# A merged rotation table, the input blocks dealt anew over the two transfer queues, and the first key product placed ahead of the first row block

## The chip, the cores and the metric

One Trainium2 chip, eight cores, each running the same program on its own four of the 32 sequences. The time is the device time of the slowest core in microseconds (us). Engines: PE is TensorE, DVE VectorE, ACT ScalarE, POOL GpSimd; SP and ACT also issue transfers ("queues" below). KB is 1024 bytes.

## The reference

Two layers over x of shape (32, 128, 128), with a context ctx of the same shape. Cut to its core:

```
x = x + attn0(layernorm(x), ctx)        # 16 heads of 8, rotary q and k, no mask
x = x + moe(layernorm(x))               # 8 experts, top 2, hidden 256
x = x + attn1(layernorm(x), ctx)        # rotary, window of 64 back, biases
x = x + bitlinear_ffn(layernorm(x))     # ternary weights, 8-bit rows
# attention: softmax(rope(q) . rope(k) / sqrt(8)) @ v, then an output product
```

## The kernel before, in words

Each core holds four sequences s = 0 to 3 of 128 rows; attention unit u = 4 * layer + s. The whole program is written out by hand: each engine has one list of calls that it runs in exactly that order (POOL from L583, PE from L940, ACT from L1132, DVE from L1442), and semaphores tie the lists. An engine whose next call waits does nothing else, whatever stands ready behind it.

**Inputs.** All weights, tables, x and ctx come in ten packs (PACKS, L89), each one transfer of 128 rows (one a partition), whose row length is its number of 4-byte words. SP issues a, b, d, f, g, i and then three bias rows (L419); ACT issues c, e, h, j (L971). In KB, with the row in bytes: a 128 (1024), b 320 (2560), c 260 (2080), d 160 (1280), e 320 (2560), f 212, g 1024 (8192), h 1024 (8192), i 512, j 834.5 (6676). Pack a has x of s = 0; b its context and the key weights; c the query weights, the query table, the head masks; d has x and context of s = 1; e has x and context of s = 2 and 3 and the value weights; j has everything of the second attention layer; f, g, h the output and expert weights.

**The first stretch.** For s = 0 DVE takes norm_stats (L1170), norm_moments and normalise, with norm_eps and inverse_std on POOL between (L462, L471); PE transposes the row block (turn_xn, L619) and ACT copies it out. project_k (L654) and project_q (L671) are products with the key and query weights, each in two halves (plain and partner columns). DVE multiplies them by the rotation table (rotate_k L1203, rotate_q L1224) and adds the halves (rotated_k L1212, rotated_q L1229). Rotation tables exist four times: for queries (with the factor 8**-0.5 in it) and for keys, in each layer. Keys, and later queries, are multiplied by a head mask into four masked copies: mask_keys_act on ACT (L1003) for u = 0 and 1, mask_keys and mask_queries on POOL else. scores (L721) are PE products of Q with the masked keys; maxima (L1235) on DVE reduces each of their two PSUM halves.

The DVE list begins: zero_values, norm_stats(0,0), norm_moments, normalise(0), rotate_k(0), rotated_k(0), rotate_q(0), norm_stats(0,1), rotated_q(0), norm_moments(0,1), rotate_k(1), norm_stats(0,2), rotated_k(1), norm_stats(0,3), norm_moments(0,2), normalise(1), maxima(0,0), normalise(2), maxima(0,1), rotate_q(1). norm_stats(0,1) waits for pack d and norm_stats(0,2) and (0,3) wait for pack e (L1161 to L1163). The PE list begins: ten warm products (keep_warm, L608, bf16 products with 512 columns whose result is dropped), turn_xn(0), eight warm, project_k(0), project_q(0), six warm, project_k(1) (waits for d), scores(0), three warm, turn_xn(1), project_k(2) (waits for e), one warm, turn_xn(2), project_q(1), project_v(0), project_q(2), turn_max(0), scores(1).

Of the kernel before, what the change touches and what calls it, by code (L numbers as in the profile page):

```python
# [10 lines left out]
ALU = mybir.AluOpType  # L11
# [4 lines left out]
B_ALL, S, D = 32, 128, 128  # L16
B = B_ALL // NCORES
H = 16
DH = D // H
# [13 lines left out]
ROWS = 4  # L33
PER_ROW = H // ROWS
# [55 lines left out]
    "a": (("x0", D), ("ident", 128)),  # L90
    "b": (("ctx0", S), ("wk0", 2 * D), ("ropek0", 2 * 128)),
    "c": (("wq0", 2 * D), ("ropeq0", 2 * 128), ("hmask", PER_ROW), ("pick", PER_ROW)),
    "d": (("x1", D), ("ctx1", S), ("identb", 64)),
# [4 lines left out]
    "i": (("fw1", F), ("fw2", FC * D)),  # L98
    "j": (("wk1", 2 * D), ("wq1", 2 * D), ("wv1", D), ("rope1", 4 * 128), ("mask", ROWS * 2 * 64), ("bq", 2), ("bk", 2),
          ("bv", 1)),  # L100
# [4 lines left out]
def build(nc, t, out):  # L105
    ctx = ExitStack()
    with ctx:
# [15 lines left out]
        def split(name, n):  # L123
            return packed(name).rearrange("p (a d) -> p a d", a=n)
# [3 lines left out]
        wq, wk, wv = [split("wq0", 2), split("wq1", 2)], [split("wk0", 2), split("wk1", 2)], [packed("wv0"), packed("wv1")]  # L128
        rope_q = [split("ropeq0", 2), split("rope1", 4)[:, 0:2, :]]
        rope_k = [split("ropek0", 2), split("rope1", 4)[:, 2:4, :]]  # L130
        ident, iota, hmask, picksmall, wg = (packed(name) for name in ("ident", "iota", "hmask", "pick", "wg"))
# [218 lines left out]
        def unseen(eng, s, v):  # L350

            new = v > reached.get((id(eng), s.name), 0)
            if new:
                reached[id(eng), s.name] = v
            return new
# [61 lines left out]
        @block.sync  # L417
        def _(sp):
            for p in "abdfgi":  # L419
                sp.dma_start(packs[p][:, :], t[f"pack_{p}"]).then_inc(loaded[p], 16)  # L420
            sp.dma_start(bo[:, :], t["bo"].broadcast_to([128, D])).then_inc(loaded_bo, 16)
            sp.dma_start(fb1[:, :], t["fb1"].broadcast_to([128, F])).then_inc(loaded_fbias, 16)
            sp.dma_start(fb2[:, :], t["fb2"].broadcast_to([128, D])).then_inc(loaded_fbias, 16)

            for s in range(B):
                sp.wait_ge(f_out, s + 1)
                sp.dma_start(out[:, s, :], yout[s][:, :]).then_inc(out_done, 16)
            sp.wait_ge(out_done, 16 * B)

        @block.gpsimd  # L430
        def _(pool):
# [10 lines left out]
            def constants(i):  # L442
                if i == 4:
                    if unseen(pool, v_zeroed, 1):
                        pool.wait_ge(v_zeroed, 1)
                if i == 5:
                    if unseen(pool, consts_set, ZEROS_SET):
                        pool.wait_ge(consts_set, ZEROS_SET)
                buffer, value = [(msplit[:, :, :].bitcast(F32), 0.0), (absmax[:, :, :], 1.0), (V[1][:, 0:2, :], 0.0), (V[1][:, 2:4, :], 0.0),
                                 (per_head[0][:, :, :, DH], 1.0), (per_head[1][:, :, :, DH], 1.0)][i]  # L450
                pool.memset(buffer, value).then_inc(consts_set, 1)
# [44 lines left out]
            def rotate_k1(j):  # L496
                L, first, n = KEYS[j]
                if unseen(pool, k_biased, layer1_run(j) + 1):
                    pool.wait_ge(k_biased, layer1_run(j) + 1)
                pool.tensor_tensor(ktmp[j][:, :, :].rearrange("p a (b t) -> p a b t", b=n),  # L500
                                   kbias[j][:, :, :].rearrange("p a (b t) -> p a b t", b=n),
                                   rope_k[L].unsqueeze(2).broadcast_to([128, 2, n, 128]), ALU.mult
                                   ).then_inc(k_turning, 1)
# [78 lines left out]

            constants_small(); constants(0); constants(1); constants(2); constants(3); norm_eps(0, 0)  # L583
            inverse_std(0, 0); constants(4); norm_eps(0, 1); inverse_std(0, 1); norm_eps(0, 2); inverse_std(0, 2)
            spread_pick(); mask_queries(0); mask_queries(1); mask_keys(2); norm_eps(0, 3); mask_keys(3)
# [13 lines left out]
        def _(pe):  # L599
# [58 lines left out]
            def project_q(u):  # L658
                L, _ = sequence(u)
                if u == 0:  # L660
                    if unseen(pe, loaded["c"], 16):
                        pe.wait_ge(loaded["c"], 16)
                if L == 1:
                    layer1_ready()
                for used, times in held_before(("q", u)):
                    if unseen(pe, used, times):
                        pe.wait_ge(used, times)
                if unseen(pe, xnT_sb, u + 1):
                    pe.wait_ge(xnT_sb, u + 1)
                for i in range(2):  # L670
                    mm = pe.matmul(bank("q", u)[:, i * 128:(i + 1) * 128], wq[L][:, i, :], xnT[u % 2][:, :],  # L671
                                   start=True, stop=True, skip_group_check=True)
                mm.then_inc(q_ps, 1)
# [265 lines left out]

            keep_warm(10, "xn", 0); turn_xn(0); keep_warm(8, "k", 0); project_k(0); project_q(0); keep_warm(6, "xn", 2); project_k(1)  # L940
            scores(0); keep_warm(3, "xn", 2); turn_xn(1); project_k(2); keep_warm(1, "xn", 2); turn_xn(2)
            project_q(1); project_v(0); project_q(2); turn_max(0); scores(1); scores_turned(0); scores(2)
# [26 lines left out]
        def _(act):  # L969
            def second_queue():  # L970
                for p in "cehj":  # L971
                    act.dma_start(packs[p][:, :], t[f"pack_{p}"]).then_inc(loaded[p], 16)
# [158 lines left out]

            first_table(); second_queue(); xnT_out(0); mask_keys_act(0); xnT_out(1); mask_keys_act(1); xnT_out(2)  # L1132
            v_out(0); mT_out(0); exps(0, 0); exps(0, 1); xnT_out(3); mT_out(1); oT_out(0); exps(1, 0); exps(1, 1)
# [21 lines left out]
        def _(dve):  # L1155
            def zero_values():
                dve.memset(V[0][:, :, :], 0.0).then_inc(v_zeroed, 1)

# [38 lines left out]
            def rotate_k(j):  # L1197
                L, first, n = KEYS[j]
                if unseen(dve, k_ps, j + 1):
                    dve.wait_ge(k_ps, j + 1)  # L1200
                if unseen(dve, loaded["bj"[L]], 16):
                    dve.wait_ge(loaded["bj"[L]], 16)
                dve.tensor_tensor(ktmp[j][:, :, :].rearrange("p a (b t) -> p a b t", b=n),  # L1203
                                  bank("k", j)[:, 0:2 * n * 128].rearrange("p (a b t) -> p a b t", a=2, b=n),
                                  rope_k[L].unsqueeze(2).broadcast_to([128, 2, n, 128]), ALU.mult
                                  ).then_inc(k_turning, 1)
# [8 lines left out]
            def rotate_q(u):  # L1215
                L, _ = sequence(u)
                if L == 0 and unseen(dve, q_ps, u + 1):
                    dve.wait_ge(q_ps, u + 1)
                if L == 1 and unseen(dve, q_biased, u - B + 1):
                    dve.wait_ge(q_biased, u - B + 1)  # L1220
                if unseen(dve, loaded["cj"[L]], 16):
                    dve.wait_ge(loaded["cj"[L]], 16)
                both = qbias[u % 2][:, :, :] if L else bank("q", u)[:, 0:256].rearrange("p (a t) -> p a t", a=2)
                dve.tensor_tensor(qtmp[u % 2][:, :, :], both, rope_q[L], ALU.mult).then_inc(q_turning, 1)  # L1224

# [215 lines left out]

            zero_values(); norm_stats(0, 0); norm_moments(0, 0); normalise(0); rotate_k(0); rotated_k(0)  # L1442
            rotate_q(0); norm_stats(0, 1); rotated_q(0); norm_moments(0, 1); rotate_k(1); norm_stats(0, 2)
# [33 lines left out]
def constants():  # L1477
# [14 lines left out]
    rope = []  # L1492
    for L, f in enumerate(freqs):
        ang = pos[:, None] * f.astype(np.float32)[None, :]
        c, s = np.cos(ang), np.sin(ang)
        j = np.arange(DH)
        pair, second = (j // 2, j % 2) if L == 0 else (j % (DH // 2), j // (DH // 2))
        cc, ss = c[:, pair].T, (s[:, pair] * np.where(second, 1.0, -1.0)).T
        q_scale = np.float32(DH ** -0.5)
        tables = np.stack([cc * q_scale, ss * q_scale, cc, ss], 0)  # L1500
        rope.append(np.tile(tables, (1, H, 1)).transpose(1, 0, 2))
    out["rope"] = np.stack(rope, 1).astype(np.float32)
    p = np.arange(128)
    out["hmask"] = ((p[:, None] // DH) % PER_ROW == np.arange(PER_ROW)[None, :]).astype(np.float32)
    row = (p % 32)[:, None]
# [68 lines left out]
```

## Time and profile before

| | us |
|---|---|
| three runs of the kernel before | 112.36, 112.67, 113.62 (median 112.67) |
| the profiled execution | 111.53 |
| its span on the slowest core, core 6 | 109.3 |
| spans of cores 0 to 7 | 109.1, 108.3, 108.3, 109.3, 108.6, 108.9, 109.3, 109.0 |
| busy on core 6 | PE 99.7, DVE 72.0, ACT 59.8, POOL 51.2 |

The span runs from the first to the last instruction of a core, and 111.53 - 109.3 = 2.2 us of the execution's time lie around it. PE's busy time includes the warm products at the start. Times in the rows below are us from the start of the span of the core named.

### The profile page before, as it was taken

Reading aid. Unit: us, or ns where it says so; the run is one execution under the profiler, and the core shown is the slowest. Engines: PE = TensorE matmul, PEld = TensorE weight load, DVE = VectorE, ACT = ScalarE, POOL = GpSimd, SP = SyncE. Lnnn points to the kernel's source line nnn. Section 1 sums busy time; section 2 is a strip of 40 time slices with the busy share of each in tenths; the row PEclk is TensorE's granted clock in tenths of the full one; section 3 lists DMA queues with packets and bytes.
Section 4 is the critical chain, followed back from the end, with each engine's and each line's share of the span. In section 5 each row is a group of like instructions: output and inputs, shape, how many; then the busy total and the mean of one; then the engine's idle time right before and its main releaser. Section 6 shows DMA issues by size and latency. Waiting matters only on the chain.

```text
span 109.3 us, 2921 instructions; the slowest of 8 cores (108.3 to 109.3 us)
## 1 busy us (share of the span) xinstructions
PE 99.7 (91%) x1104; PEld 69.7 (64%) x1104; DVE 72.0 (66%) x245; ACT 59.8 (55%) x149; POOL 51.2 (47%) x101
## 2 busy tenths in 40 slices
PE   6998995898999999999999999999889989799771
PEld 2264582474786889979999986595446537433440
DVE  5415999765962425529573868998975427999871
ACT  5004354465579483364466563281287388598970
POOL 8600768104704262968941448930999004362000
PEclk9999999999999999999999999999999999999997
DMA  3999999700000000000000000000000000000012
GB/s 59 196 248 315 297 325 301 191 19 6 0 0 0 6 3 3 0 6 0 0 0 0 0 6 0 0 3 6 0 0 6 0 6 0 0 3 0 0 30 72
DMA packets 2462, 5.75 MB, mean 53 GB/s; under 512 B 272, under 2 KB 1424, under 8 KB 2192
## 3 DMA queue, kind: packets, MB, share of 16 engines
q1 hardware_dynamic: 1872, 3.07, 9.9%
q10 hardware_dynamic: 576, 2.50, 8.1%
q8 instruction: 9, 0.15, 0.5%
q14 instruction: 5, 0.04, 0.1%
HBM read 5.30 MB, written 0.26 MB: 51 GB/s over the span
## 4 chain that ended last, share of the span: by engine, by line
PE 47%; DVE 15%; issue 9%; ACT 9%; POOL 8%; DMA 8%; SPq 1%; DVEq 0%; ACTq 0%; POOLq 0%
PE PS L869 12%; PE PS L884 11%; DMA pack_d<-in_pack_d 8%; DVE nmax L1235 6%; PE PS L721 4%; PE PS L780 4%; PE PS L753 3%; POOL Qmasked L492 3%; ACT hact L1113 2%; ACT P L1044 2%; PE PS L654 2%; POOL fw1q L539 1%; PE PS L855 1%; POOL fw2q L539 1%; DVE pack_e L1342 1%
## 5 line engine op out<-in xcount | busy, mean ns | idle before, releaser
L1235 DVE TENSOR_REDUCE nmax<-PS 128x8 f32<-128x1024 f32 x16 | 19.1, 1219 | 3.9 <-PE PS L721 3.8
L1085 ACT ACTIVATE hid<-PS,pack_f 128x128 f32<-128x128 f32 (+1 forms) x48 | 16.4, 401 | 8.7 <-PE PS L869 8.4
L1044 ACT ACTIVATE P<-PS 128x1024 f32<-128x1024 f32 x16 | 15.9, 1027 | 5.4 <-PE PS L761 5.4
L462 POOL TENSOR_SCALAR var_eps<-moments 128x1 f32<-128x1 f32 x16 | 3.6, 227 | 28.5 <-DVE moments L1175 28.4
L869 PE MATMUL PS<-xgT,pack_g 128*128 128x128 f32 (+1 forms) x96 | 16.7, 312 | 0.0
L884 PE MATMUL PS<-pack_h,hid 128*128 128x128 f32 x128 | 16.7, 276 | 0.0
L884 PEld LDWEIGHTS PS<-pack_h,hid 128*128 128x128 f32 x128 | 15.6, 192 | 0.2
L869 PEld LDWEIGHTS PS<-xgT,pack_g 128*128 128x128 f32 x96 | 13.8, 191 | 0.8
L721 PE MATMUL PS<-Kmasked,Q 32*128 32x512 f32 x64 | 9.1, 639 | 1.9 <-DVE nmax L1235 1.5
L608 PE MATMUL PS<-warm 128*128 128x512 bf16 x28 | 9.0, 469 | 1.0 <-POOL warm L435 1.0
L471 POOL TENSOR_TENSOR rstd<-var_eps,minus_half 128x1 f32<-128x1 f32 x16 | 9.0, 568 | 0.6
L753 PE MATMUL PS<-Qmasked,K 32*128 32x512 f32 x64 | 9.0, 632 | 0.1
L492 POOL TENSOR_TENSOR Qmasked<-Q,pack_c 128x512 f32<-128x512 f32 x8 | 8.2, 1040 | 1.0 <-DVE Q L1229 1.0
L780 PE MATMUL PS<-P,V 128*32 128x128 f32 x256 | 8.4, 276 | 0.0
L987 ACT COPY xnT<-PS 128x128 f32<-128x128 f32 x8 | 2.1, 261 | 9.3 <-PE PS L619 9.2
L780 PEld LDWEIGHTS PS<-P,V 128*32 128x32 f32 x256 | 6.4, 109 | 1.1 <-issue 0.3
L1342 DVE SCALAR_TENSOR_TENSOR pack_e<-PS,comb,pack_e 128x128 f32<-128x128 f32 x16 | 5.5, 346 | 2.1 <-PE PS L884 1.7
L608 PEld LDWEIGHTS PS<-warm 128*128 128x128 bf16 x28 | 3.0, 115 | 5.3 <-issue 3.0
L481 POOL TENSOR_TENSOR Kmasked<-K,pack_c 128x512 f32<-128x512 f32 x6 | 6.2, 1039 | 0.4 <-DVE K L1212 0.4
L500 POOL TENSOR_TENSOR ktmp<-kbias,pack_j 128x512 f32<-128x512 f32 x2 | 2.5, 1270 | 6.5 <-ACT kbias L1011 6.5
L1342 DVE SCALAR_TENSOR_TENSOR pack_a<-PS,comb,pack_a 128x128 f32<-128x128 f32 x8 | 2.7, 344 | 4.2 <-PE PS L884 4.0
L761 PEld LDWEIGHTS PS<-mT,pick 32*128 32x128 bf16 x128 | 2.8, 93 | 4.3 <-issue 4.3
(175 smaller groups left out, 192.3 us busy)
## 6 DMA issues: line engine op xcount, KB each, us to landing
pack_h<-in_pack_h ACTq DMA_DIRECT2D x1, 1024.0 KB, 12.0
pack_g<-in_pack_g SPq DMA_DIRECT2D x1, 1024.0 KB, 18.2
pack_j<-in_pack_j ACTq DMA_DIRECT2D x1, 834.5 KB, 18.1
pack_i<-in_pack_i SPq DMA_DIRECT2D x1, 512.0 KB, 18.4
pack_b<-in_pack_b SPq DMA_DIRECT2D x1, 320.0 KB, 6.0
pack_e<-in_pack_e ACTq DMA_DIRECT2D x1, 320.0 KB, 8.2
pack_c<-in_pack_c ACTq DMA_DIRECT2D x1, 260.0 KB, 4.9
fb<-in_fb SPq DMA_DIRECT2D x1, 256.0 KB, 16.7
```

The source lines that it names most:

```text
L471: pool.tensor_tensor(rstd[:, ln, s:s + 1], var_eps[:, ln, s:s + 1], minus_half[:, :], ALU.pow).then_inc(rstd_ready[ln], 1)
L492: pool.tensor_tensor(Q4[u % 4][:, :, :], Q[u][:, :].unsqueeze(1).broadcast_to([128, PER_ROW, 128]), hmask.unsqueeze(2).broadcast_to([128, ...
L608: pe.matmul(bank(*use)[:, 0:512], warm[:, :], warm[:, :].unsqueeze(1).broadcast_to([128, 4, 128]), start=True, stop=True)
L721: mm = pe.matmul(into[r], Q[u][row_group(r), :], K4[u][row_group(r), :, :], start=(L == 0), stop=True, skip_group_check=True)
L753: pe.matmul(into[r], K[L][row_group(r), s, :], Q4[u % 4][row_group(r), :, :], start=(L == 0), stop=False, skip_group_check=True)
L780: mm = pe.matmul(bank("o", u)[32 * i:32 * i + 32, 128 * p:128 * p + 128], V[L][:, s, first:first + 32], P[u % 4][:, h, :], start=(a == 0), ...
L869: mm = pe.matmul(bank("hid", g, e)[:, c * n * 128:(c + 1) * n * 128], w1[:, e, c * 128:(c + 1) * 128], xgT[g][:, :, :], start=True, stop=T ...
L884: mm = pe.matmul(bank("y", g, e)[:, b * 128:(b + 1) * 128], hid[expert(g, e) % HID_BUFFERS][:, c, b, :], w2[:, e, c, :], start=(c == 0), s ...
L1044: act.activation(P[u % 4][:, 8 * p:8 * p + 8, :], bank("turned", u, p).rearrange("p (h q) -> p h q", h=8), ACT.Exp).then_inc(exp_ready, 1)
L1085: act.activation(hid[expert(g, e) % HID_BUFFERS][:, c, 0:n, :], bank("hid", g, e)[:, c * n * 128:(c + 1) * n * 128].rearrange("p (b q) -> ...
L1235: dve.tensor_reduce(nmax[:, u, 8 * p:8 * p + 8], bank("max", u, p).rearrange("p (h k) -> p h k", h=8), AX.X, ALU.max, negate=True).then_in ...
L1342: dve.scalar_tensor_tensor(x, bank("y", g, e)[:, b * 128:(b + 1) * 128], comb[:, first + b, e:e + 1], x, ALU.mult, ALU.add).then_inc(m_y_a ...
```

## The change

1. The layout of the packs: one rotation table for each layer (unscaled) instead of two; the factor 8**-0.5 moves into the head mask. The table of layer 0 moves from b and c into c, the query weights leave c for a pack of their own, q. Row bytes after: a 1024, b 1536, c 1056, q 1024, d, e, f, g, h, i as before, j 5652. In KB: b 192, c 132, q 128, j 706.5.
2. The queues: SP issues a, c, d, e, f, g, i; ACT issues b, q, then the first table activation, then j, h.
3. PE's list: six warm, project_k(0), three warm, turn_xn(0), two warm, project_q(0), two warm, project_k(1), two warm, scores(0), and on as before.
4. DVE zeroes V of layer 0 in two memsets, the last quarter after rotated_k(0); POOL moves one memset (constants(3)) behind inverse_std(0,0).

```diff
@@ -88,15 +88,16 @@
 PACKS = {
     "a": (("x0", D), ("ident", 128)),
-    "b": (("ctx0", S), ("wk0", 2 * D), ("ropek0", 2 * 128)),
-    "c": (("wq0", 2 * D), ("ropeq0", 2 * 128), ("hmask", PER_ROW), ("pick", PER_ROW)),
+    "b": (("ctx0", S), ("wk0", 2 * D)),
+    "c": (("rope0", 2 * 128), ("hmask", PER_ROW), ("pick", PER_ROW)),
+    "q": (("wq0", 2 * D),),
     "d": (("x1", D), ("ctx1", S), ("identb", 64)),
...
     "g": (("w1", E * HID),),
     "h": (("w2", E * NCH * D),),
     "i": (("fw1", F), ("fw2", FC * D)),
-    "j": (("wk1", 2 * D), ("wq1", 2 * D), ("wv1", D), ("rope1", 4 * 128), ("mask", ROWS * 2 * 64), ("bq", 2), ("bk", 2),
+    "j": (("wk1", 2 * D), ("wq1", 2 * D), ("wv1", D), ("rope1", 2 * 128), ("mask", ROWS * 2 * 64), ("bq", 2), ("bk", 2),
           ("bv", 1)),
 }
...
@@ -126,8 +127,7 @@
         X = [packed(f"x{s}") for s in range(B)]
         ctxT = [packed(f"ctx{s}") for s in range(B)]
...
-        rope_q = [split("ropeq0", 2), split("rope1", 4)[:, 0:2, :]]
-        rope_k = [split("ropek0", 2), split("rope1", 4)[:, 2:4, :]]
+        rope = [split("rope0", 2), split("rope1", 2)]
...
         identb = packed("identb").bitcast(BF16)
@@ -416,7 +416,7 @@
         @block.sync
         def _(sp):
-            for p in "abdfgi":
+            for p in "acdefgi":
...
@@ -441,8 +441,8 @@
             def constants(i):
                 if i == 4:
-                    if unseen(pool, v_zeroed, 1):
-                        pool.wait_ge(v_zeroed, 1)
+                    if unseen(pool, v_zeroed, 2):
+                        pool.wait_ge(v_zeroed, 2)
                 if i == 5:
                     if unseen(pool, consts_set, ZEROS_SET):
                         pool.wait_ge(consts_set, ZEROS_SET)
@@ -499,7 +499,7 @@
...
-                                   rope_k[L].unsqueeze(2).broadcast_to([128, 2, n, 128]), ALU.mult
+                                   rope[L].unsqueeze(2).broadcast_to([128, 2, n, 128]), ALU.mult
                                    ).then_inc(k_turning, 1)
             def rotated_k1(j):
@@ -580,8 +580,8 @@
                     pool.wait_ge(loaded_fbias, FBIAS_LOADS)
...
-            constants_small(); constants(0); constants(1); constants(2); constants(3); norm_eps(0, 0)
-            inverse_std(0, 0); constants(4); norm_eps(0, 1); inverse_std(0, 1); norm_eps(0, 2); inverse_std(0, 2)
+            constants_small(); constants(0); constants(1); constants(2); norm_eps(0, 0)
+            inverse_std(0, 0); constants(3); constants(4); norm_eps(0, 1); inverse_std(0, 1); norm_eps(0, 2); inverse_std(0, 2)
...
@@ -658,8 +658,8 @@
             def project_q(u):
                 L, _ = sequence(u)
                 if u == 0:
-                    if unseen(pe, loaded["c"], 16):
-                        pe.wait_ge(loaded["c"], 16)
+                    if unseen(pe, loaded["q"], 16):
+                        pe.wait_ge(loaded["q"], 16)
                 if L == 1:
                     layer1_ready()
                 for used, times in held_before(("q", u)):
@@ -937,8 +937,8 @@
                                    stop=(c == FC - 1))
                 mm.then_inc(f_y_ps, 1)
-            keep_warm(10, "xn", 0); turn_xn(0); keep_warm(8, "k", 0); project_k(0); project_q(0); keep_warm(6, "xn", 2); project_k(1)
-            scores(0); keep_warm(3, "xn", 2); turn_xn(1); project_k(2); keep_warm(1, "xn", 2); turn_xn(2)
+            keep_warm(6, "xn", 0); project_k(0); keep_warm(3, "xn", 0); turn_xn(0); keep_warm(2, "q", 0); project_q(0)
+            keep_warm(2, "xn", 2); project_k(1); keep_warm(2, "xn", 2); scores(0); keep_warm(3, "xn", 2); turn_xn(1); project_k(2); keep_warm(1, "xn", 2); turn_xn(2)
...
@@ -967,8 +967,8 @@
         @block.scalar
         def _(act):
-            def second_queue():
-                for p in "cehj":
+            def second_queue(those):
+                for p in those:
...
             def first_table():
@@ -1129,7 +1129,7 @@
...
-            first_table(); second_queue(); xnT_out(0); mask_keys_act(0); xnT_out(1); mask_keys_act(1); xnT_out(2)
+            second_queue("bq"); first_table(); second_queue("jh"); xnT_out(0); mask_keys_act(0); xnT_out(1); mask_keys_act(1); xnT_out(2)
...
@@ -1153,8 +1153,8 @@
         @block.vector
         def _(dve):
-            def zero_values():
-                dve.memset(V[0][:, :, :], 0.0).then_inc(v_zeroed, 1)
+            def zero_values(first, n):
+                dve.memset(V[0][:, first:first + n, :], 0.0).then_inc(v_zeroed, 1)
             def norm_stats(ln, s):
                 if ln == 0:
@@ -1198,11 +1198,11 @@
                 L, first, n = KEYS[j]
                 if unseen(dve, k_ps, j + 1):
                     dve.wait_ge(k_ps, j + 1)
-                if unseen(dve, loaded["bj"[L]], 16):
-                    dve.wait_ge(loaded["bj"[L]], 16)
+                if unseen(dve, loaded["cj"[L]], 16):
+                    dve.wait_ge(loaded["cj"[L]], 16)
...
-                                  rope_k[L].unsqueeze(2).broadcast_to([128, 2, n, 128]), ALU.mult
+                                  rope[L].unsqueeze(2).broadcast_to([128, 2, n, 128]), ALU.mult
                                   ).then_inc(k_turning, 1)
             def rotated_k(j):
@@ -1221,7 +1221,7 @@
                 if unseen(dve, loaded["cj"[L]], 16):
                     dve.wait_ge(loaded["cj"[L]], 16)
...
-                dve.tensor_tensor(qtmp[u % 2][:, :, :], both, rope_q[L], ALU.mult).then_inc(q_turning, 1)
+                dve.tensor_tensor(qtmp[u % 2][:, :, :], both, rope[L], ALU.mult).then_inc(q_turning, 1)
             def rotated_q(u):
                 if unseen(dve, q_turning, u + 1):
@@ -1439,7 +1439,7 @@
...
-            zero_values(); norm_stats(0, 0); norm_moments(0, 0); normalise(0); rotate_k(0); rotated_k(0)
+            zero_values(0, 3); norm_stats(0, 0); norm_moments(0, 0); normalise(0); rotate_k(0); rotated_k(0); zero_values(3, 1)
...
@@ -1496,12 +1496,11 @@
         j = np.arange(DH)
...
-        q_scale = np.float32(DH ** -0.5)
-        tables = np.stack([cc * q_scale, ss * q_scale, cc, ss], 0)
+        tables = np.stack([cc, ss], 0)
...
     out["rope"] = np.stack(rope, 1).astype(np.float32)
     p = np.arange(128)
-    out["hmask"] = ((p[:, None] // DH) % PER_ROW == np.arange(PER_ROW)[None, :]).astype(np.float32)
+    out["hmask"] = ((p[:, None] // DH) % PER_ROW == np.arange(PER_ROW)[None, :]).astype(np.float32) * np.float32(DH ** -0.5)
     row = (p % 32)[:, None]
     heads = np.arange(PER_ROW)[None, :]
...
@@ -1543,7 +1542,7 @@
...
         "fw1": [a["L1_ffn_W1"].T],
...
-        "ropeq0": [consts["rope"][:, 0, 0:2]], "ropek0": [consts["rope"][:, 0, 2:4]], "rope1": [consts["rope"][:, 1]],
+        "rope0": [consts["rope"][:, 0]], "rope1": [consts["rope"][:, 1]],
...
     }
     arrays = {
```

## Rows read from the trace of the kernel before

**Rows 1.** Spans and granted clock of two cores, before.
```profile
core 1: 108.3 us, clock 0.994
...
core 6: 109.3 us, clock 0.993
```
**Rows 2.** The chain that ended last, core 6: start us, us, what.
```profile
1.64 8.40 DMA pack_d<-in_pack_d
...
10.08 0.72 PE PS L654 x4
```
**Rows 3.** The timeline of DVE, core 6: start us, us, instruction.
```profile
1.23 1.82 DVE L1157 MEMSET V<- 128x2112 f32 x1 [1.23 <-PEq L1567]
...
11.17 0.28 DVE L1170 BATCH_NORM_STATS2 stats<-pack_e 128x6 f32<-128x128 f32 x1
...
12.08 1.22 DVE L1235 TENSOR_REDUCE nmax<-PS 128x8 f32<-128x1024 f32 x1
```
**Rows 4.** The timeline of DVE on core 1, the same two instructions.
```profile
10.03 0.28 DVE L1170 BATCH_NORM_STATS2 stats<-pack_e 128x6 f32<-128x128 f32 x1
...
10.94 1.22 DVE L1235 TENSOR_REDUCE nmax<-PS 128x8 f32<-128x1024 f32 x1
```
**Rows 5.** The timeline of the two queues, core 6: when each transfer was issued.
```profile
0.73 0.38 SPq L420 DMA_DIRECT2D pack_a<-in_pack_a  x1
1.10 0.40 ACTq L972 DMA_DIRECT2D pack_c<-in_pack_c  x1
1.16 0.43 SPq L420 DMA_DIRECT2D pack_b<-in_pack_b  x1
1.54 0.45 ACTq L972 DMA_DIRECT2D pack_e<-in_pack_e  x1
1.64 0.42 SPq L420 DMA_DIRECT2D pack_d<-in_pack_d  x1
2.02 0.45 ACTq L972 DMA_DIRECT2D pack_h<-in_pack_h  x1
2.10 0.43 SPq L420 DMA_DIRECT2D pack_f<-in_pack_f  x1
```
**Rows 6.** The transfers, core 6: KB each, us from issue to landing.
```profile
pack_h<-in_pack_h ACTq DMA_DIRECT2D x1, 1024.0 KB, 12.0
...
pack_b<-in_pack_b SPq DMA_DIRECT2D x1, 320.0 KB, 6.0
pack_e<-in_pack_e ACTq DMA_DIRECT2D x1, 320.0 KB, 8.2
pack_c<-in_pack_c ACTq DMA_DIRECT2D x1, 260.0 KB, 4.9
...
pack_f<-in_pack_f SPq DMA_DIRECT2D x1, 212.0 KB, 12.1
pack_d<-in_pack_d SPq DMA_DIRECT2D x1, 160.0 KB, 8.4
pack_a<-in_pack_a SPq DMA_DIRECT2D x1, 128.0 KB, 2.6
```
**Rows 7.** The transfers on core 1, the same columns.
```profile
pack_b<-in_pack_b SPq DMA_DIRECT2D x1, 320.0 KB, 4.8
...
pack_f<-in_pack_f SPq DMA_DIRECT2D x1, 212.0 KB, 10.6
pack_d<-in_pack_d SPq DMA_DIRECT2D x1, 160.0 KB, 6.5
```
**Rows 8.** The timeline of PE, core 6.
```profile
2.66 2.75 PE L608 MATMUL PS<-warm 128*128 128x512 bf16 x6
...
5.54 1.89 PE L608 MATMUL PS<-warm 128*128 128x512 bf16 x8
...
10.72 1.14 PE L721 MATMUL PS<-Kmasked,Q 32*128 32x512 f32 x8
...
19.40 1.14 PE L721 MATMUL PS<-Kmasked,Q 32*128 32x512 f32 x8 [1.46 <-DVE nmax L1235]
```

## The prediction

> **What bounds the kernel now.** I read the spans of the cores first, then the chain that ended last, then the timelines of the first 20 us and the transfers. The chain begins with one long piece, a transfer: from 1.64 to 10.04 us the end of the kernel waits for pack d [rows 2]. Then project_k(1) runs, DVE turns the keys, and at 11.17 it takes norm_stats(0,2), at 12.08 the first maxima [rows 3]. From there on DVE and PE hand the work to each other in fixed order. Whether a delay here reaches the end can be read from the cores of this same execution. On core 1 pack d landed at 1.64 + 6.5 = 8.1 [rows 5, 7], norm_stats(0,2) ran at 10.03 and the first maxima at 10.94 [rows 4], 1.14 us ahead of core 6; its span is 1.0 us shorter [rows 1]. So nine tenths or more of a shift at the first maxima arrive at the end, and I count it whole.
>
> What decides the stretch is therefore when packs d and e land. Landing is issue plus duration [rows 5, 6]: a 0.73 + 2.6 = 3.33; c 6.0; b 7.16; e 9.74; d 10.04; h 14.0; f 14.2. Two things are to be seen. Transfers land in pairs, one of each queue: c with b, e with d, h with f. The last pair is the telling one: f has 212 KB and h 1024 KB, they were issued within 0.1 us of each other, and they land within 0.2 us of each other. A queue does not get its share in bytes; a row of one queue seems to go beside a row of the other, whatever their lengths (every pack has 128 rows), and a short transfer is slowed to the pace of the long one beside it. And the rates: between a and the pair c, b 580 KB in 3.83 us, 151 KB a us; then 480 KB in 2.88 us, 167; then 1236 KB in 4.16 us, 297. Long rows move bytes better. On core 1 [rows 7] the last two are 480 / 2.17 = 221 and 1236 / 4.57 = 270.
>
> **The change, the transfers.** SP now has a, c, d, e, f; ACT has b, q, j, h. Before, ACT's first issue was at 1.10 since first_table stood ahead of it; SP's first was at 0.73 [rows 5]. With b ahead of first_table, both queues start at about 0.73, j follows at about 1.6 to 2.0, while b and q are still under way, so neither queue runs dry. The pairs become a with b (320 KB), c with q (260), d with j (866.5), e with h (1344). Pack e, which stood second on ACT beside d, now stands fourth on SP beside the longest rows there are.
> - a and b: 3.33 + 192 / 151 = 4.6. c and q: 260 / 151 = 1.7, so 6.3.
> - d and j, at 290 KB a us (between core 6's 297 and core 1's 270, nearer to the first): 3.0, so d lands at 9.3, 0.7 us ahead of before.
> - e and h: 1344 / 290 = 4.6, so e lands at 13.9, 4.2 us behind before.
>
> Why is that not hidden? norm_stats(0,2) waits for e and stands on DVE ahead of rotated_k(1), normalise(1), maxima(0,0) and maxima(0,1); its place is not changed. Queued behind it is all of DVE's work, and for that wait PE's turn_xn(1), ACT's masked keys of u = 1, and POOL's norm_eps(0,2). project_k(2) on PE waits for e too. The instruction moves from 11.17 [rows 3] to 13.9: +2.8 us. On core 1 (a taken as on core 6, short rows at 221, long ones at 270) e lands at 3.33 + 452 / 221 + 2210.5 / 270 = 13.6 against 10.03 [rows 4], +3.5, to a span of 111.8; core 6 comes to 109.3 + 2.8 = 112.1 and stays the slowest.
>
> The bounds. Below: short rows at 221 KB a us, long ones at 297: 3.33 + 452 / 221 + 2210.5 / 297 = 12.8, +1.6. Above: if a short transfer costs by being one, c and b took 3.83, so b, c and q take 5.75 and the rest goes at 270: 3.33 + 5.75 + 8.19 = 17.3, +6.1. I take 13.9, since the pair rates are the nearest rows; the sum can be off by one such pair's difference.
>
> A rule of the Trainium skill bears on it (DMA: Bandwidth & Descriptors, "Queues, rings and completion order"): each engine of the transfers takes turns between the queues, and drains a whole packet of some 9 to 17 descriptors from one before it switches. With 8 rows of a pack on each engine that would be one whole transfer in turn. By it the order would be a, b, c, q, d, j, e, h, and e would not have to wait for h; the trace agrees in that the queues alternate, and speaks against it in f and h landing together [rows 5, 6]. What it would make of the time is the second rival.
>
> **The other parts, and what covers them.** All of these lie ahead of e's landing, which is why I cost them at nothing. The merged table changes no instruction's size; 512 words a row less are read (128 KB for each layer), and no later stage of the chain waits for a transfer. The memset of 1.82 us [rows 3] is split, 1.37 ahead of the first row block and 0.46 behind rotated_k(0); the first part ends at 2.6, before a lands. On PE, project_k(0) at 4.6 takes about 0.6, three warm products 0.7 to 1.4, turn_xn(0) then at about 6.3, project_q(0) at about 7.3, so Q's product is ready at about 8, ahead of d at 9.3. project_k(1) (0.72 in rows 2) now has two warm products between it and scores(0), 1.89 / 8 = 0.24 each [rows 8]: scores(0) starts at 9.3 + 0.7 + 0.5 = 10.5 and ends at 11.7, where before it was 10.72 to 11.86. If e were early this would cost up to 0.5 us against a start right behind the product; so far maxima(0,0) stood 2.0 us behind d's landing, by DVE's own queue, and half of that cover would remain. Should the first warm products stay at the slow pace (2.75 / 6 = 0.46 [rows 8]) past b's wait, PE's list is some 2 us later, scores(0) ends at 13.7, still before the maxima at 14.8.
>
> The sum: the profiled execution 111.5 + 2.8 = 114.3. That execution is 1.1 us below the median of the runs shown, 112.67, and the measured time is compared with such runs: 112.67 + 2.8 = 115.4.
>
> **The rivals.**
> 1. The clock falls. PE ends scores(0) and three warm products at 12.4 and waits for xn of s = 1 until about 14.9, 2.5 us; the longest wait shown in this stretch is 1.46 us, and the products behind it ran at the full pace [rows 8]. If products ran at 1.2 instead of 2.4 GHz behind the wait, as the first warm products did, the 8 products of a scores call take about 2.2 instead of 1.14 us and the stretch up to the third scores call about 2 us more: 117.4. For it: the gap is 1 us longer than any shown here. Against it: the warm products before it. 12 in 100.
> 2. Whole transfers in turn. e lands when a, b, c, q, d, j and e are in, 1766.5 KB; between 1188 KB at 10.04 and 2424 KB at 14.2 that is 12.0, so +0.8: 113.5. For it: the strict alternation of landings, c before b, e before d. Against it: h before f would have left 0.7 us between them. 10 in 100.
> 3. The queues share by bytes. e ends SP's first 740 KB when ACT has had as much: 1480 KB, 11.0; norm_stats(0,2) stays at 11.0 to 11.2, the time at 112.5. Against it: f's 820 KB of SP's would have landed far ahead of h's 1604 of ACT's. 9 in 100.
> 4. The other side: short rows get past long ones, so that the six input packs (a, b, c, q, d, e, 1060 KB) are in before j and h take much. Then e lands at 7.16 + 352 / 167 = 9.3 with d ahead of it, norm_stats(0,2) runs 1.9 us earlier than before, and the time is 110.8, faster by 1.7%. It decides if e lands before 10.0, that is, if DVE waits at project_k(1) and not at e. For it: the first four packs are small and both queues start at 0.73. Against it: f beside h again. 11 in 100.
>
> **How the numbers follow.** The forecast, 115.4, has 58 in 100, with a range of its own of 114.2 to 117.7 (+1.6 to +5, the upper bound cut since the pair rates would all have to be wrong). A measurement of this kernel can tell about 1% from no change. Slower by over 1%: the forecast and rival 1, 70 in 100. Within 1%: rivals 2 and 3, 19. Faster by over 1%: rival 4, 11. The range 112.4 to 117.8 leaves out rival 4, a part of rival 3 and the upper bound.
>
> **What would show it.** In the changed profile: b issued at about 0.7; a and b, c and q, d and j, e and h landing in pairs; e at 13 to 15 us on the slowest core and d at about 9; DVE idle before norm_stats(0,2) for some 3 us, released by pack e; the chain that ended last going through pack e and no longer d; the first maxima at about 14.8 and everything behind it later by the same amount. The forecast is wrong if e lands before 12 us, if DVE is not idle ahead of L1170, or if the later stages take back what the first has lost.

## The result, and the profile after

The changed kernel took 117.95 us (median of four runs, 116.55 to 118.55) where the kernel before took 112.52 in the same comparison: ratio 1.0424, 95% interval 1.0296 to 1.0552. Medians here are over all runs of a kernel, ratios over its fast ones alone, which leaves out a run that lies over 1.5% above the fastest. The forecast was 115.4 us with a range of 112.4 to 117.8. The median lies 0.15 us above that range; by the ratio, 112.67 * 1.0424 = 117.4, the change lies inside it. The direction and the wait were foreseen, about half of the size was not. The profiled execution, the shortest of the four, took 116.55 us, with these spans:

```profile
core 4: 112.6 us, clock 1.000
core 5: 114.4 us, clock 0.970
...
core 7: 112.7 us, clock 1.000
```

The spans differ with the clock: cores 4 and 7, the only ones at 1.000, end first. The transfers on core 5, the slowest (KB, us from issue to landing), answer to [rows 6]:

```profile
pack_h<-in_pack_h ACTq DMA_DIRECT2D x1, 1024.0 KB, 12.9
...
pack_j<-in_pack_j ACTq DMA_DIRECT2D x1, 706.5 KB, 9.0
...
pack_e<-in_pack_e SPq DMA_DIRECT2D x1, 320.0 KB, 11.3
pack_f<-in_pack_f SPq DMA_DIRECT2D x1, 212.0 KB, 12.8
...
pack_d<-in_pack_d SPq DMA_DIRECT2D x1, 160.0 KB, 6.4
```

With the times of issue (d 1.63, j 1.70, e 2.10, h 2.12, f 2.57), d landed at 8.0, j at 10.7, e at 13.4, h at 15.0 and f at 15.4. What that did to DVE and PE is in the timeline of core 5, which answers to [rows 3, 8]:

```profile
10.23 0.82 PE L608 MATMUL PS<-warm 128*128 128x512 bf16 x3
13.47 0.29 DVE L1170 BATCH_NORM_STATS2 stats<-pack_e 128x6 f32<-128x128 f32 x1 [4.21 <-DMA pack_e<-in_pack_e]
...
14.38 1.22 DVE L1235 TENSOR_REDUCE nmax<-PS 128x8 f32<-128x1024 f32 x1
14.52 0.48 PE L619 MATMUL PS<-pack_a,xn 128*128 128x128 f32 x1 [3.47 <-DVE xn L1180]
...
14.79 1.92 PE L654 MATMUL PS<-pack_e,pack_b 128*128 128x128 f32 x8
...
15.77 1.22 DVE L1235 TENSOR_REDUCE nmax<-PS 128x8 f32<-128x1024 f32 x1
...
24.03 1.14 PE L721 MATMUL PS<-Kmasked,Q 32*128 32x512 f32 x8 [1.45 <-DVE nmax L1235]
```

In brackets stands the engine's idle time ahead of an instruction and what ended it. DVE waited 4.21 us for pack e, with the first scores done over 3 us before, and the first maxima started at 14.38 instead of 12.08 [rows 3]. PE waited 3.47 us behind it, and came back at half its pace. The windows of PE on core 5 show it. Behind each window stand its length and PE's busy time with the number of its instructions, then the granted clock as a share of full speed, the transfers' busy share and GB/s:

```profile
12.00:14.00 2.00, 0.00 (x0) 0.75 1.04 300
14.00:16.00 2.00, 1.48 (x7) 0.50 1.00 334
16.00:18.00 2.00, 2.00 (x11) 0.50 1.03 284
18.00:20.00 2.00, 2.00 (x12) 0.54 0.57 124
```

0.50 is the lower of the two levels, 1.2 GHz instead of 2.4. PE was idle from 11.05 to 14.52; the clock fell inside this gap, at 13.0, and came back at about 19.8. The eight matmuls of project_k(2) took 1.92 us, where before, on core 6, they took 1.06. From the start of the second maxima to the third scores it was 24.03 - 15.77 = 8.26 us; before, on core 6, 19.40 - 13.47 = 5.93. So up to the third scores core 5 lost 4.6 us, 2.3 by the late pack and 2.3 by the clock, and the sum of what comes later neither gives back nor adds: the last output block starts 4.6 us later too (111.63 against 107.00). The other half us of the span lies behind it, where the last transfer runs. The lines of core 6 before:

```profile
12.56 1.06 PE L654 MATMUL PS<-pack_e,pack_b 128*128 128x128 f32 x8
...
13.47 1.22 DVE L1235 TENSOR_REDUCE nmax<-PS 128x8 f32<-128x1024 f32 x1
...
107.00 0.35 DVE L1439 SCALAR_TENSOR_TENSOR yout<-PS,outscale,xb 128x128 f32<-128x128 f32 x1 [0.60 <-PE PS L936]
```

and the last output block of core 5 after:

```profile
111.63 0.35 DVE L1439 SCALAR_TENSOR_TENSOR yout<-PS,outscale,xb 128x128 f32<-128x128 f32 x1 [0.60 <-PE PS L936]
```

The same stretch, from the second maxima to the third scores, took 7.1 to 7.4 us on the other five cores whose clock fell, so the clock cost them 1.2 to 1.5 us, and 5.93 on cores 4 and 7. The chain that ended last says in one line what stood in its place of pack d [rows 2]:

```profile
2.10 11.34 DMA pack_e<-in_pack_e
14.52 0.48 PE PS L619
15.00 1.71 PE PS L654 x8
```

The profile's page also says what the transfers moved, in GB/s for each fortieth of the span (2.7 us before, 2.9 after). Here is that line for core 6 before, then for core 5 of the changed kernel:

```profile
GB/s 59 196 248 315 297 325 301 191 19 6 0 0 0 6 3 3 0 6 0 0 0 0 0 6 0 0 3 6 0 0 6 0 6 0 0 3 0 0 30 72
...
GB/s 62 224 240 308 305 311 178 128 14 0 3 6 0 0 6 3 3 0 0 6 0 0 0 0 6 0 3 0 6 0 6 0 6 0 0 3 0 0 28 70
```

The rate before does not wait for the long rows to reach some 300 GB/s: it was 304 from 7.16 to 10.04 us, while only e and d landed, and 303 from there to 14.2. What landed in a stretch is therefore not what moved in it; rows of packs that land later were already under way. This matters for the prediction's rates, below.

### The profile page after: what moved, and what is told of

It reads as the page before. It is cut to its first block, busy times and chain, and to the rows that moved or that the text cites. A ratio compares the mean times of both kernels' runs of the same rounds, so it can differ in the third digit from the quotient of the medians.

```text
span 114.4 us, 2904 instructions; the slowest of 8 cores (112.6 to 114.4 us)
## 1 busy us (share of the span) xinstructions
PE 101.1 (88%) x1095; PEld 71.3 (62%) x1095; DVE 72.6 (63%) x246; ACT 59.9 (52%) x149; POOL 51.3 (45%) x101
## 3 DMA queue, kind: packets, MB, share of 16 engines
q1 hardware_dynamic: 2016, 3.20, 10.2%
## 4 chain that ended last, share of the span: by engine, by line
PE 50%; DVE 11%; DMA 10%; ACT 9%; issue 9%; POOL 8%; SPq 1%; DVEq 0%; ACTq 0%; POOLq 0%
PE PS L869 11%; PE PS L884 11%; DMA pack_e<-in_pack_e 10%; PE PS L721 5%; DVE nmax L1235 4%; PE PS L780 4%; PE PS L753 3%; POOL Qmasked L492 3%; PE PS L654 2%; ACT hact L1113 2%; PE PS L685 2%; PE PS L671 2%; ACT P L1044 2%; POOL fw1q L539 1%; PE PS L855 1%
## 5 line engine op out<-in xcount | busy, mean ns | idle before, releaser
L608 PE MATMUL PS<-warm 128*128 128x512 bf16 x19 | 7.4, 506 | 1.0 <-POOL warm L435 1.0
L619 PE MATMUL PS<-pack_a,xn 128*128 128x128 f32 x8 | 2.5, 336 | 3.6 <-DVE xn L1180 3.5
## 6 DMA issues: line engine op xcount, KB each, us to landing
pack_j<-in_pack_j ACTq DMA_DIRECT2D x1, 706.5 KB, 9.0
```

Of the source, the lines that this page charges most:

```text
L608: pe.matmul(bank(*use)[:, 0:512], warm[:, :], warm[:, :].unsqueeze(1).broadcast_to([128, 4, 128]), start=True, stop=True)
```

## The experiments

The eleven kernels below ran on three chips, four, four and three on each. The ratio is to the kernel before on the same chip, whose median was 111.7 to 111.8 us; ratios from different chips are compared with that caution. Where the edit is to the changed kernel, the diff is against it.

**Pack e back beside d (e_on_act).**

```diff
-            for p in "acdefgi":
+            for p in "acdfgi":
-            ... first_table(); second_queue("jh")
+            ... first_table(); second_queue("ejh")
```

> The changed kernel with pack e moved from SP's fourth place to ACT's third, ahead of j and h (SP: a, c, d, f, g, i; ACT: b, q, e, j, h). My theory (what is lost is the wait of norm_stats(0,2) for a pack e that goes beside h): d and e form a pair of 480 KB behind 580 KB, so both land at 8 to 9.5 us, DVE no longer idles ahead of norm_stats(0,2), the first maxima start at 10.2 to 11.2 us instead of 14.4, the clock stays at its upper level, and the time is 111.0 to 112.0, below the kernel before. Rival (the new order of the PE list, the split memset or the merged table cost the time themselves): pack e lands early and the time stays at 115 or more.

Measured: 112.69 us, ratio 1.0075 (1.0052 to 1.0098). Moving one transfer takes back most of the 4 to 5%. On core 6, the slowest, e landed at 1.71 + 6.3 = 8.0, DVE did not wait for it, and the clock held. The rival falls: neither list nor table holds the bulk. But the gain that I expected beside it did not come: the time is above the kernel before, not below it. The first maxima started at 11.96 on core 6 (10.25 to 11.51 on the others), where I had expected 10.2 to 11.2, and the second 2.14 us after the first instead of 1.39. The next experiments ask for these two.

**j and h swapped (h_before_j).**

```diff
-            ... second_queue("jh")
+            ... second_queue("hj")
```

> The changed kernel with j and h swapped on ACT (b, q, h, j). Row beside row: d now goes beside h (1024 + 160 KB) and e beside j (706.5 + 320 KB); e still lands when all of a, b, c, q, d, e, h, j are in, at about 13.5 to 14.5 us, with d 0.5 to 1 us later than in the changed kernel, and the time stays within 1% of it. Rival (whole transfers in turn): e then has to wait for h but not for j, 2084 KB instead of 1766 KB, and would land about 1.1 us later than in the changed kernel, and d not later at all. Rival (queues share by bytes): neither d nor e moves.

Measured: 115.58 us, ratio 1.0360 (1.0318 to 1.0401). On core 1, the slowest, norm_stats(0,2) ran at 13.31, released by pack e; over the eight cores it ran at 12.6 to 13.9, in the changed kernel at 13.3 to 14.6. d lands later than in the changed kernel on most cores: where DVE waited for it, norm_stats(0,1) ran at 10.1 to 11.1 on five cores, in the changed kernel at 8.1 to 9.4 on all. So d is slowed by the length of what goes beside it, and e does not wait a microsecond longer for h. Both rivals fall as they were put: whole transfers in turn (e later, d not) and shares by bytes (neither moves). Row beside row has the directions right and not the sizes: on six cores d landed 0.7 to 2.7 us later, where 0.5 to 1 was expected, and norm_stats(0,2) came some 0.7 us earlier and not at the same time; why is not shown. The time is 0.6 to 1.2 points of ratio below the changed kernel's (1.0424, 1.0476), about the 1% that I had allowed.

**More warm products in the gap (more_warm).**

```diff
-            ... scores(0); keep_warm(3, "xn", 2); turn_xn(1); ...
+            ... scores(0); keep_warm(15, "xn", 2); turn_xn(1); ...
```

> The changed kernel with 15 warm products behind scores(0) instead of 3. Theory (half of what is lost is the clock, which falls in PE's wait for pack e): with PE idle for only 1 us or so the granted clock stays at the upper level on all cores, the third scores call starts 5.9 us after the second maxima as before (8.3 in the slowest core of the changed kernel), pack e lands where it did, and the time falls by 1.3 to 2.3 us, to 115.7 to 116.6. Rival (the late pack is the whole loss, the clock is hidden under DVE's work): the time stays at 117.9.

Measured: 114.99 us, ratio 1.0266 (1.0230 to 1.0302). On core 4, the slowest, the pack is as late as in the changed kernel, and the clock holds:

```profile
11.41 3.41 PE L608 MATMUL PS<-warm 128*128 128x512 bf16 x15
14.03 0.29 DVE L1170 BATCH_NORM_STATS2 stats<-pack_e 128x6 f32<-128x128 f32 x1 [3.59 <-DMA pack_e<-in_pack_e]
...
16.33 1.21 DVE L1235 TENSOR_REDUCE nmax<-PS 128x8 f32<-128x1024 f32 x1
...
22.25 1.14 PE L721 MATMUL PS<-Kmasked,Q 32*128 32x512 f32 x8 [1.46 <-DVE nmax L1235]
```

From the second maxima to the third scores it is 5.92 us again, and PE's wait for xn of s = 1 is 1.44 us at most on any core. Twelve products whose result nobody reads save about 2% (1.0266 against 1.0476 of the next run, on another chip), more than the 1.3 to 2.3 us that I had expected below 117.9. What is left, 2.7% or 3.0 us, is near the forecast's 2.8; in these runs it is the late pack with all else of the change. They do not keep the clock in every execution: in one of the four (117.89 us) core 0 was at 0.970 and 3.7 us longer than any other core, at 115.7.

**The changed kernel again (after_again)**, unchanged, beside later versions.

> The changed kernel itself, beside the versions of it that were run later, on their chip. If the versions are to be compared with it, it should be at 1.035 to 1.05 of the kernel before, that is 115.7 to 117.4 where before is 111.8; pack e at 13 to 14.5 us, and the clock falls behind it on some cores.

Measured: 117.3 us, ratio 1.0476 (1.0433 to 1.0518). Its eight cores split as the first ones did: core 5, at a clock of 1.000, 111.4 us; core 7, at 0.970, 115.2.

**e and h swapped in the kernel before (before_h_e).**

```diff
-                for p in "cehj":
+                for p in "chej":
```

> The kernel before with e and h swapped on ACT (c, h, e, j), nothing else. It makes pack e late by itself: c with b, h with d, e with f, so e lands near 14 us and d at about 12.5 to 13.5. Theory (the lateness of the packs is the cause, not the rest of the change): norm_stats(0,2) at 14 to 14.6 instead of 11.2, the time at 115.4 if the clock holds and 117 to 118 if it falls in PE's wait. Rival (something else in the change costs the time): the kernel before keeps 112.5 to 113.5.

Measured: 115.62 us, ratio 1.0345 (1.0315 to 1.0375). Nothing but the order of two transfers, and 3.9 us are lost. This version makes d late as well as e, and DVE waited mostly for d: 1.5 to 2.8 us on the eight cores, against at most 1.2 for e. On core 5, the slowest (span 113.2), d landed at 12.3, norm_stats(0,2) ran at 13.77 without a wait for e, and the first scores ran at half pace (2.09 us instead of 1.14) after PE had waited 2.17 us for d. So it shows that a late pack beside h costs this much in the old lists too; how much of it is e alone it does not show.

**The two tables alone (layout_only):** the kernel before with the merged tables; b without its table, the one table in c beside the query weights, j shorter.

> The kernel before with the merged rotation tables alone: b shrinks from 320 to 192 KB, j from 834.5 to 706.5 KB, c has the query weights and the one table; queues, lists and memsets as before. Theory (pack d is the wait that sets the first scores, and lands when a, c, b, e, d are in): 128 KB less ahead of d at 151 to 167 KB a us, d lands 0.5 to 0.8 us earlier, the time falls by 0.4 to 0.8 us, to 111.0 to 111.4 where before is 111.7. Rival (the landing goes by the number of rows, not by bytes): no move.

Measured: 111.55 us, ratio 0.9981 (0.9968 to 0.9994). The merged table is worth 0.2 us, not 0.4 to 0.8. Averaged over the eight cores, d landed 0.4 us earlier than before (8.6 against 9.0) and b 0.35 (6.2 against 6.5), though on core 5, the slowest, b landed at 1.16 + 6.1 = 7.3 in both kernels. Neither gain reached the first scores. On core 5 d was in at 1.64 + 6.8 = 8.4, but project_k(0) started only at 7.95, behind eight warm products (5.50, 2.60 us, partly at the slow pace), with b in since 7.3; the keys' turning started at 8.59, and norm_stats(0,1) ran at 9.59 and not at d's landing. On all eight cores project_k(0) started later than before (6.97 to 7.95 against 6.86 to 7.81). The rival, no move of the landings, holds for b on core 5 and not over the cores.

**POOL's memset in its old place (pool_back).** To e_on_act:

```diff
-            ... constants(2); norm_eps(0, 0)
-            inverse_std(0, 0); constants(3); constants(4); ...
+            ... constants(2); constants(3); norm_eps(0, 0)
+            inverse_std(0, 0); constants(4); ...
```

> e_on_act with POOL's memset constants(3) back in its old place ahead of norm_eps(0,0). Theory (what e_on_act still lacks against the kernel before is partly that normalise(0) on DVE, 0.97 us, runs beside this 0.98 us memset and ends with it, where before it took 0.35): normalise(0) takes 0.35 again, the row block's transposition and the query's product come up to 0.6 us earlier, and the time falls by 0.3 to 0.6 us against e_on_act. Rival (the 0.97 us are of DVE's own making, or the query chain is not what sets the first scores): normalise(0) stays at 0.97, or the time does not move.

Measured: 112.08 us, ratio 1.0025 (1.0000 to 1.0050). normalise(0) took 0.34 to 0.35 us on every core, not 0.97. In the changed kernel it had run like this (core 5):

```profile
5.19 0.98 POOL L451 MEMSET V<- 128x1056 f32 x1
...
5.28 0.97 DVE L1180 TENSOR_SCALAR xn<-pack_a,moments,rstd 128x128 f32<-128x128 f32 x1 [1.00 <-POOL rstd L471]
```

**PE's list of before (old_pe).** pool_back with the list of the kernel before up to scores(0).

> pool_back with PE's list of the kernel before (ten warm, turn_xn(0), eight warm, project_k(0), project_q(0), six warm, project_k(1), scores(0)); packs and queues as in e_on_act. It undoes the part of the change called the first key product ahead of the rows' turn. Theory: the key product ahead gains nothing, since PE's slow pace and the warm products, not pack a, set when the query product ends, and the two warm products ahead of scores(0) cost 0.4 us: the time lies within 0.5 us of pool_back, on either side. Rival (the key product ahead is what makes the input order pay): 0.7 us or more slower than pool_back.

Measured: 113.56 us, ratio 1.0149 (1.0087 to 1.0210), 1.5 us above pool_back. Here my theory fell: with b early, the new list does pay. On core 1, the slowest, the eight warm products ahead of project_k(0) ran from 6.44 at the slow pace (3.62 us), and project_k(0) started at 9.86, 5.5 us behind b's landing at 4.4; on the other cores it started at 7.3 to 8.3, in pool_back at 3.7 to 4.7. The old list has eighteen warm products ahead of project_k(0) and the new one six, so the run does not tell the order of the two products from the number of the warm ones.

**Fewer warm products (few_warm).** To pool_back:

```diff
-            keep_warm(6, "xn", 0); project_k(0); keep_warm(3, "xn", 0); turn_xn(0); keep_warm(2, "q", 0); project_q(0)
-            keep_warm(2, "xn", 2); project_k(1); keep_warm(2, "xn", 2); scores(0); ...
+            keep_warm(8, "xn", 0); project_k(0); turn_xn(0); keep_warm(1, "q", 0); project_q(0)
+            keep_warm(2, "xn", 2); project_k(1); scores(0); ...
```

> pool_back with fewer warm products on the path: eight warm, project_k(0), turn_xn(0), one warm, project_q(0), two warm, project_k(1), scores(0) with none between. Theory (in e_on_act PE itself is late: 3 + 2 warm products at the slow pace and 2 ahead of scores(0), 1.5 + 1.0 + 0.4 us): scores(0) starts 0.8 to 1.5 us earlier than in e_on_act, on the slowest core at 9.3 to 10, and the time is 110.3 to 111.2, below the kernel before. Rival (without them the clock rises later or falls, so that the products cost what was saved): the time is that of pool_back or above.

Measured: 111.52 us, ratio 0.9944 (0.9909 to 0.9979), the first version of the changed kernel below the kernel before, by less than hoped (110.3 to 111.2 were expected). Four of its ten runs, 111.76 to 112.45, are not in the ratio; over all ten the medians are 111.52 against 111.79, 0.998. The first scores started at 7.9 to 9.5. In the profiled execution, one of those four, the clock of core 7, its slowest, fell to 0.50 at about 8 us and the first scores there ran at half pace (1.96 us). PE had had a gap of 1.09 us ahead of turn_xn(0) and smaller ones behind it; that the gap was the cause is not shown.

**The mask waits for the normalisation (pool_waits).** To pool_back:

```diff
-            spread_pick(); mask_queries(0); ...
+            spread_pick(); pool.wait_ge(xn_ready, 3); mask_queries(0); ...
```

> pool_back with one more wait on POOL: mask_queries(0) does not start before normalise(2) on DVE is done. Theory (what e_on_act and pool_back lack against the kernel before is that normalise(2) on DVE, 1.07 to 1.10 us, runs beside POOL's mask_queries(0) of 1.04 us and ends with it, where before it took 0.34 just ahead of it): normalise(2) takes 0.34 again, from the first to the second maxima it is 1.39 us as before and not 2.15, and the time falls by 0.6 to 0.8 us against pool_back, to 111.2 to 111.5. Rival (the longer normalise(2) has another cause, or the delayed mask costs as much later): 2.15 us stay, or the time does not fall.

Measured: 111.69 us, ratio 0.9974 (0.9944 to 1.0004), 0.5 points below pool_back's 1.0025 (1.0000 to 1.0050). The two intervals just touch, and 0.6 to 0.8 us were expected where 0.4 came. In e_on_act, core 6, it had been

```profile
13.05 1.04 POOL L492 TENSOR_TENSOR Qmasked<-Q,pack_c 128x512 f32<-128x512 f32 x1
13.10 1.07 DVE L1180 TENSOR_SCALAR xn<-pack_e,moments,rstd 128x128 f32<-128x128 f32 x1
```

and now, core 7, it is

```profile
12.63 0.34 DVE L1180 TENSOR_SCALAR xn<-pack_e,moments,rstd 128x128 f32<-128x128 f32 x1
...
13.05 1.04 POOL L492 TENSOR_TENSOR Qmasked<-Q,pack_c 128x512 f32<-128x512 f32 x1 [0.43 <-DVE xn L1180]
```

with the two maxima 1.39 to 1.40 us apart on all eight cores. A wait that is added to POOL lets the short instruction on the path go first and gives DVE 0.7 us back at this place; that the whole time falls with it is likely, and not clear of the noise.

**Both (few_warm_waits):** few_warm with that wait and two warm products between project_k(0) and turn_xn(0).

> few_warm with the same wait on POOL and two warm products back between project_k(0) and turn_xn(0), where PE stood idle for up to 1.1 us and the next stretch on one core ran at the slow pace. Theory: both losses are gone, no product behind 8 us is at the slow pace on any core, from first to second maxima 1.39 us on all cores, and the time is 110.3 to 111.2, the lowest of all. Rival (the slow stretch on that core has nothing to do with PE's gap, or the two products delay turn_xn(0)): no lower than few_warm, 0.994 of before.

Measured: 110.27 us (110.14 to 110.76, six runs), ratio 0.9855 (0.9829 to 0.9881): 1.5% faster than the kernel before. The granted clock stays at 1.00 from 7.5 to 25 us on all eight cores, where in few_warm it fell on core 7. How the gain over few_warm divides is not shown: there normalise(2) had taken 0.34 us already on seven of eight cores, so the wait on POOL had little left to save. The first maxima start at 9.6 to 11.4 on the eight cores. On the slowest the wait for pack d is the last one again:

```profile
9.33 0.29 DVE L1170 BATCH_NORM_STATS2 stats<-pack_d 128x6 f32<-128x128 f32 x1 [1.71 <-DMA pack_d<-in_pack_d]
9.99 1.14 PE L721 MATMUL PS<-Kmasked,Q 32*128 32x512 f32 x8
```

## Why the prediction was right in its direction and half short

- *What bounds the kernel, and that a shift at the first maxima reaches the end.* Right: 4.6 us up to the third scores, 4.6 at the last output block.
- *b issued at 0.7, both queues from the start.* Right (0.72 on ACT).
- *Transfers land in pairs.* Right for the place, too strict for the times. a and b, c and q landed within 0.2 us of each other, but d landed 2.7 us ahead of its partner j and e 1.6 us ahead of h. Short rows do get ahead to a part, which [rows 6] did not show.
- *The rates, 151, 167 and 297 KB a us, "long rows move bytes better".* Wrong, and e's time came out near by luck. The rates divide what landed in a stretch by its length, while the transfers moved 221 GB/s from 3.33 to 7.16 us on core 6 before and 304 from 7.16 to 10.04. In the changed kernel c and q needed 0.7 us behind a and b on core 5 and not 1.7 (they landed at 4.6, forecast 6.3), and d, j, e and h needed 10.4 and not 7.6 (h at 15.0, forecast 13.9). The two errors nearly cancel for e: forecast 13.9, measured 13.4 on core 5 and 13.3 to 14.5 on the eight; d was forecast at 9.3 and landed at 8.0 (7.7 to 9.3).
- *norm_stats(0,2) moves by 2.8 us and nothing hides it.* The mechanism is right; it moved by 2.3 on the slowest core (13.47 against 11.17) and to 13.3 to 14.6 on the eight. With the clock kept, more_warm is 3.0 us above the kernel before.
- *"Nine tenths or more of a shift arrive at the end".* The rows give 1.0 / 1.14 = 0.88, so a little less; the 4.6 us of core 5 arrived whole.
- *The clock.* This is the term that was mis-sized. I made it a rival at 12 in 100 with a price of 2 us, since no row showed a fall; but the rows held no wait of PE longer than 1.46 us either [rows 8]. A wait of 2.5 us was forecast and 3.5 came, since d and with it the first scores were earlier than worked out and left PE more time to idle. The clock fell on six of eight cores; the price was 2.3 us on core 5, the slowest, and 1.2 to 1.5 on the other five. Rival 1, at 117.4, was the nearest to the measured time. The forecast of 115.4 fits the version whose clock was kept, 114.99. That the first warm products ran at 1.2 GHz was read from their pace alone (0.46 against 0.24 us); the column of the granted clock stands at 1.00 there.
- *The other parts cost nothing, covered by e.* Right as long as e was late. One was misjudged: POOL's moved memset stretches normalise(0) by 0.6 us, and I had named DVE's and POOL's instructions side by side without asking whether they run side by side. Under e's wait it cost nothing; without it, 0.5 points of ratio (e_on_act against pool_back).
- *Rival 4, short rows getting ahead of long ones.* Part of it is true for d, not enough for e: it decides below 10 us, and e landed at 13.4.
- *The rule of the Trainium skill* (DMA: Bandwidth & Descriptors, "Queues, rings and completion order", a whole packet from one queue in turn) would have put e at 12.0 by my working. In the changed kernel's profile no core had norm_stats(0,2) before 13.2, and h_before_j shows no extra microsecond for e. Rival 2 as it was put has 1766.5 KB in when e lands; on core 5 the transfers had moved 165 GB/s up to 4.6 us and 250 from there to 13.4, some 2890 KB together, so over 1100 KB of h and the packs behind it were in before all of e was. The pieces that alternate here are smaller than a transfer, or the turns differ from engine to engine. Which of the two is open.

## What to carry to other kernels

Moving an input to a place further on in a queue is not priced by the bytes ahead of it in that queue alone, but also by what stands beside it in the other one. Here it paid to put the largest transfers behind, in both queues, and what the first stage needs ahead of them (e_on_act). Take the rate of the transfers from the profile's GB/s, not from the times of landing. Price a new wait twice, once for the engine that waits and once for PE's clock behind it; some dropped products in the gap gave back 2% here. And when a small instruction gets moved on POOL, look at which short DVE instruction on the path it will then stand beside.

## What the runs showed of the hardware that was not expected

- **DVE and POOL do not always run side by side.** A DVE TENSOR_SCALAR of 128x128 f32 that started 0.05 to 0.09 us behind a POOL instruction took 1.07 us instead of 0.34 beside a 1.04 us TENSOR_TENSOR, and 0.97 instead of 0.35 beside a 0.98 us MEMSET, ending 0.08 us behind it each time. In few_warm, core 7, it started 0.45 us behind the TENSOR_TENSOR, took 0.67 and ended 0.08 behind it too. Started first, it took 0.34. The Trainium skill has the rule (SBUF — State Buffer, "SBUF: two separate sides"): GpSimd and a DVE operation that uses both ports share one pair of ports as an exclusive lock, held for a whole instruction by whichever starts first. The trace agrees where POOL starts first. For the other order it shows no delay of POOL: in the changed kernel, core 5, POOL's started 0.20 us behind a DVE one of 0.34 and its record still has 1.04.
- **The length of PE's gap alone does not say whether the clock falls.** In one execution of the changed kernel it fell on core 5 (gap of 3.47 us) and on core 2 (2.57), and not on core 4 (2.12) or core 7 (3.23). On core 5 it fell inside the gap, at 13.0, and stayed at 1.2 GHz to 19.8; on core 2 it fell at 16.0, over 1 us after PE was back at work, and came back at 19.3. In before_h_e, core 5, it fell after a gap of 2.17.
- **A shorter transfer lands earlier by less than its bytes suggest:** pack b lost 128 of its 320 KB in layout_only, and landed 0.35 us earlier on the average of the eight cores, from 0.8 us earlier on core 1 to 0.4 later on core 6. Single cores differ by more than that, so one core's landing is no measure of it; this was seen in one kernel and not taken further.
